# Expert FFN behind a graph layer: barrier at the program's end, a last quad of three tiles, identity transposes at the start

### What does this kernel compute?

```
x = x + relu(norm_adj @ (layernorm(x) @ W.T + b))    # 128 graphs of 128 tokens x 128 features
xf = layernorm(x);  H = gelu(xf @ W1 + b1)           # 128 -> 512
probs = softmax(H @ Wg + bg)                         # 8 experts
e = argmax(probs)                                    # one expert per token
out = x + probs[e] * (H @ Wd[e] + bd[e])             # 512 -> 128
```

### Which lines change?

The block is built without the DRAIN of GpSimd at its end. The last quad has three tiles instead of four, in loads, transposes, hidden layer, expert products, results and stores. In the bodies that have no quad left to normalize (the last ones), VectorE computes the probabilities ahead of the third result and adds the biases ahead of the fourth. TensorE does 8 transposes of the identity, then the first group's adjacency transposes, moved out of the first body, then 24 more transposes of the identity.

```diff
+def tiles_of(n):
+    return T - 1 if isinstance(n, int) and n == QUADS - 1 else T
...
+        self.tiles = T - 1 if self.fixed and unroll == UB and self.n == QUADS - 1 else T
+        self.cols = slice(0, self.tiles * P)
...
-        block = ctx.enter_context(nc.Block())
+        block = ctx.enter_context(nc.Block(no_gpsimd_drain=True))
...
-                for t in range(T):
+                for t in range(q.tiles):
                     if q.fixed:
                         pool.wait_ge(res_ok, T * q.n + t + 1)
...
+            def warm(n):
+                for i in range(n):
+                    pe.transpose(ps_g[:, 0:P], ident[:], ident[:])
...
-                if nxt and not two:
+                if nxt and not two and not (isinstance(k, int) and c == A_FIRST):
                     adj_transposes(nxt)
...
-                pe.matmul(ps_h[c % 2][:], w1_hi[:, w], yhat_hi[:, q.slot2], start=True, stop=False)
+                pe.matmul(ps_h[c % 2][:, q.cols], w1_hi[:, w], yhat_hi[:, q.slot2, q.cols], start=True, stop=False)
...
-                if prev:
+                if prev and prev.tiles == T:
                     expert(prev, 3, expert_column(pe, prev, 3))
...
+            warm(8)
+            adj_transposes(group(0, 0))
+            warm(24)
             phase_a(pe, body)
...
                 if far:
                     normalize_b(far)
+                if cur and not far:
+                    probability(cur)
                 if prev:
                     results(prev, 2)
+                if cur and not far:
+                    add_bias(cur)
+                if prev and prev.tiles == T:
                     results(prev, 3)
-                if cur:
+                if cur and far:
                     probability(cur)
                     add_bias(cur)
```

More of the change, by code:

```diff
@@ L387, in load_quads @@
                         sp.wait_ge(res_ok, T * (q.n - UB + 1))
-                        load_tiles(sp, q, range(T))
+                        load_tiles(sp, q, range(q.tiles))
                 for n in range(first + UB * trips, end):
                     sp.wait_ge(res_ok, T * (n - UB + 1))
-                    load_tiles(sp, quad(0, n), range(T))
+                    load_tiles(sp, quad(0, n), range(tiles_of(n)))
             load_quads(UB, EARLY_QUADS - 1)
@@ L503, in _ @@
             for s in range(UB):
-                pool.wait_ge(stored[s], 16 * T * len(range(s, QUADS, UB)))
+                pool.wait_ge(stored[s], 16 * sum(tiles_of(n) for n in range(s, QUADS, UB)))
         @block.tensor
@@ L633, in hidden_b @@
                 w = slice(c * P, (c + 1) * P)
-                pe.matmul(ps_h[c % 2][:], w1_hi[:, w], yhat_hi[:, q.slot2], start=True, stop=False)
-                pe.matmul(ps_h[c % 2][:], w1_hi[:, w], yhat_lo[:, q.slot2], start=False, stop=False)
-                pe.matmul(ps_h[c % 2][:], w1_lo[:, w], yhat_hi[:, q.slot2], start=False, stop=True
+                pe.matmul(ps_h[c % 2][:, q.cols], w1_hi[:, w], yhat_hi[:, q.slot2, q.cols], start=True, stop=False)
+                pe.matmul(ps_h[c % 2][:, q.cols], w1_hi[:, w], yhat_lo[:, q.slot2, q.cols], start=False, stop=False)
+                pe.matmul(ps_h[c % 2][:, q.cols], w1_lo[:, w], yhat_hi[:, q.slot2, q.cols], start=False, stop=True
                           ).then_inc(bh_ps, 1)
@@ L796, in yhat_copy @@
                 after(act, bh_ps, HC * (q.n - 1))
-                act.copy(yhat_hi[:, q.slot2], ps_x[:]).then_inc(yhi_sb, 1)
+                act.copy(yhat_hi[:, q.slot2, q.cols], ps_x[:, q.cols]).then_inc(yhi_sb, 1)
             def gelu_b(q, c):
@@ L801, in gelu_b @@
                 after(act, y_ps, T * (q.n - 1))
-                act.activation(hidden_q[:, q.slot2, c], ps_h[c % 2][:], ACT.Gelu, bias=b1_col[:, c:c + 1]
+                act.activation(hidden_q[:, q.slot2, c, q.cols], ps_h[c % 2][:, q.cols], ACT.Gelu, bias=b1_col[:, c:c + 1]
                                ).then_inc(bh_sb, 1)
@@ L813, in tanh @@
             def tanh(q):
-                act.wait_ge(b_load[q.slot], 16 * T * (q.nth + 1))
+                act.wait_ge(b_load[q.slot], 16 * (T * q.nth + q.tiles))
                 after(act, prob_ok, q.n)
@@ L1164, in normalize_b @@
             def normalize_b(q):
-                dve.wait_ge(b_load[q.slot], 16 * T * (q.nth + 1))
+                dve.wait_ge(b_load[q.slot], 16 * (T * q.nth + q.tiles))
                 after(dve, yt_ps, q.n)
-                for t in range(T):
+                for t in range(q.tiles):
                     r = rows_b[:, q.slot, t]
@@ L1174, in low_part @@
                 dve.wait_ge(yhi_sb, q.n + 1)
-                dve.tensor_tensor(yhat_lo[:, q.slot2], ps_x[:], yhat_hi[:, q.slot2].bitcast(F32), ALU.subtract
+                dve.tensor_tensor(yhat_lo[:, q.slot2, q.cols], ps_x[:, q.cols],
+                                  yhat_hi[:, q.slot2, q.cols].bitcast(F32), ALU.subtract
                                   ).then_inc(ylo_sb, 1)
```

### Where does the old version spend its time?

One profiled execution on the slowest core, in us unless ns is written; L12 is line 12 of the kernel. 1 busy time (PEld: TensorE's weight loads), 2 busy tenths in 40 slices (PEclk: granted clock), 3 DMA queues, 4 the chain that ended last, 5 costly groups with the idle time before them and its releaser, 6 DMA issues.

```text
span 510.4 us, 14556 instructions
## 1 busy us (share of the span) xinstructions
PE 474.5 (93%) x3329; PEld 393.6 (77%) x3330; DVE 420.6 (82%) x1958; ACT 342.5 (67%) x724; POOL 365.6 (72%) x408
## 2 busy tenths in 40 slices
PE   1799999999999999989999999999999999999970
PEld 1677787778777777768559999999999999999960
DVE  5899999999999999997868887778777777777650
ACT  2488898889888888879775555555555555555520
POOL 3445888888888888877677777777776656656761
PEclk9999999999999999999999999999999999999995
DMA  9349234423332332210354333333333222222110
GB/s 223 99 128 262 73 110 124 116 80 102 122 108 71 122 114 74 69 41 30 90 117 99 95 98 89 97 94 92 113 108 98 75 77 78 76 76 58 42 37 0
DMA packets 68983, 48.21 MB, mean 94 GB/s; under 512 B 9011, under 2 KB 64567, under 8 KB 68928
## 3 DMA queue, kind: packets, MB, share of 16 engines
q1 hardware_dynamic: 58976, 29.73, 23.3%
q0 software_dynamic: 8448, 17.52, 10.1%
q10 hardware_dynamic: 1504, 0.35, 0.4%
HBM read 29.42 MB, written 18.66 MB: 94 GB/s over the span
## 4 chain that ended last, share of the span: by engine, by line
PE 45%; POOL 35%; issue 13%; DVE 3%; DMA 1%; ACT 0%; POOLq 0%; DVEq 0%; SPq 0%; ACTq 0%
POOL table L457 18%; POOL pow_out L436 10%; PE ps_h L634 6%; PE ps_h L635 6%; PE ps_h L636 6%; PE ps_f L648 6%; PE ps_g L648 6%; PE ps_u L648 6%; PE ps_a L648 6%; POOL rows L441 6%; PE ps_x L623 3%; DMA adj_in<-in_adj_dram 1%; POOL rows L448 1%; POOL out_dram L485 1%; DVE bn L899 0%
## 5 line engine op out<-in xcount | busy, mean ns | idle before, releaser
L485 POOL DMA_INDIRECT out_dram<-result,token x136 | 134.8, 991 | 39.4 <-issue 32.0
L457 POOL DMA_INDIRECT table<-rows,index x128 | 131.6, 1028 | 35.2 <-issue 34.7
L802 ACT ACTIVATE hidden_q<-ps_h,b_col 128x512 f32<-128x512 f32 x136 | 93.1, 686 | 87.5 <-PE ps_h L636 87.5
L759 ACT ACTIVATE hidden<-ps_h,b_col 128x512 f32<-128x512 f32 x128 | 84.8, 689 | 3.5 <-PE ps_h L558 3.5
L634 PE MATMUL ps_h<-yhat_hi,w_hi 128*128 128x512 f32 x136 | 64.6, 475 | 0.3 <-ACT hidden_q L802 0.3
L556 PE MATMUL ps_h<-x2hat_hi,w_hi 128*128 128x512 f32 x128 | 59.5, 465 | 1.6 <-issue 0.8
L436 POOL TENSOR_TENSOR pow_out<-pow_in,minus_half 128x8 f32<-128x8 f32 x32 | 53.3, 1665 | 9.9 <-DVE pow_in L1009 9.9
L635 PE MATMUL ps_h<-yhat_lo,w_hi 128*128 128x512 f32 x136 | 53.6, 394 | 0.0
L636 PE MATMUL ps_h<-yhat_hi,w_lo 128*128 128x512 f32 x136 | 53.6, 394 | 0.0
L441 POOL TENSOR_TENSOR rows<-pow_in,minus_half 128x4 f32<-128x4 f32 x32 | 33.3, 1042 | 26.6 <-DVE pow_in L1009 26.6
L558 PE MATMUL ps_h<-x2hat_hi,w_lo 128*128 128x512 f32 x128 | 50.6, 395 | 0.0
(11 more groups left out here) (143 smaller groups left out, 1171.5 us busy)
## 6 DMA issues: line engine op xcount, KB each, us to landing
rows_b<-table SPq DMA_DIRECT2D x136, 69.5 KB
x_in<-in_x_dram SPq DMA_DIRECT2D x32, 256.0 KB, 3.2
adj_in<-in_adj_dram SPq DMA_DIRECT2D x32, 256.0 KB, 3.6
out_dram<-result,token POOLq DMA_INDIRECT x136, 2.3
wd_sb<-in_L_ffn_Wd_dram SPq DMA_DIRECT2D x4, 512.0 KB, 8.2
table<-rows,index POOLq DMA_INDIRECT x128, 2.7
table<-filler SPq DMA_DIRECT2D x9, 69.5 KB
bd_all<-in_L_ffn_bd_dram SPq DMA_DIRECT2D x1, 512.0 KB, 6.9
```

Source lines behind the costliest of these rows:

```text
L457: pool.indirect_dma_start(table, bass.IndirectOffsetOnAxis(ap=index[:, n % UR, t:t + 1], axis=0), rows[:, n % UR, t], None).then_inc(scatt ...
L485: pool.indirect_dma_start(out_rows, bass.IndirectOffsetOnAxis(ap=token[:, q.slot, t:t + 1], axis=0), result[:, q.slot, t], None, bounds_ch ...
L759: act.activation(hidden[:, c], ps_h[c % 2][:], ACT.Gelu, bias=b1_col[:, c:c + 1]).then_inc(h_sb, 1)
L802: act.activation(hidden_q[:, q.slot2, c], ps_h[c % 2][:], ACT.Gelu, bias=b1_col[:, c:c + 1]).then_inc(bh_sb, 1)
```

### How long did it take before?

| what | value |
|---|---|
| time, median of 3 | 512.76 us (512.26 to 513.06) |
| profiled execution: its own time | 512.19 us |
| profiled execution: span | 510.4 us |
| TensorE busy | 474.5 us, 93% |
| VectorE busy | 420.6 us, 82% |
| ScalarE busy | 342.5 us, 67% |
| GpSimd busy | 365.6 us, 72% |

### Faster or slower?

The edit saved 2.6% of the run time.

| what | before | after |
|---|---|---|
| time, median | 512.91 us (512.26 to 514.2, 4 runs) | 499.91 us (498.91 to 500.43, 4 runs) |
| ratio of the times, 95% interval | | 0.9741 (0.9717 to 0.9766) |
| profiled execution: its own time, span | 512.19, 510.4 us | 499.95, 498.2 us |
| last store's issue | 498.45 us | 495.49 us |
| from there to the end of the span | 11.95 us | 2.7 us |

A forecast was written before the change was run, and what follows sets the result against it. The prediction took GpSimd's stores to set the time at the program's end. From 512.76 us it subtracted 3.4 us for stores, 3.0 us for the DRAIN and 0.2 us for the start: about 506.2 us, range 503.0 to 509.2.

The forecast's parts named there:

- the DRAIN: End of GpSimd's program: removing this instruction saves about 3 us, an estimate that could be 1 to 6.
- The empty stretch: From 499.43 us to the span's end at 510.4 us: 11.0 us of landing, drain, barrier and program end, 8.9 without landing.
- The filler tile and the sooner probabilities: GpSimd's last stores: one store of 1.28 us goes, waits of 1.40 and 0.97 us close; 3.4 us saved.
- The identity transposes: Start of the kernel: a faster clock shortens TensorE's work, but VectorE's addition starts no earlier; 0 to 0.5 us gained.
- The way to the other side: Slower case: 24 transposes at 0.42 us each hold mix 5.2 us, the DRAIN's wait moves; 514.6 us, chance of slower 0.02.

### Why was the prediction wrong: the DRAIN was 9 us, not 3?

The main cause of the 13.0 us is the DRAIN, the instruction that the block put at the end of GpSimd's program. With that DRAIN alone put back, the changed kernel went from 499.91 to 508.45 us, and the time from the last store's issue to the end of the span from 2.7 to 11.8 us. The prediction put 1 to 6 us on it, 3 us as the likeliest; it is 9.1 us in the trace. That term was mis-sized by about 6 us, and this is the step that failed: the sum came to 506.2 us instead of 499.9 us.

- **The empty stretch.** The prediction counted 11.0 us without a record behind the last store's end, took the landing off, kept 8.9 us, and gave the DRAIN a third of it without a row that says so. It also took the 2.1 us of landing from the end of the store's instruction, while they count from its issue: 498.45 + 2.1 = 500.55 us leaves 9.9 us. Barrier and program end are small: after the change the last store lands near 497.7 us and the span ends 0.5 us later. So nearly all of the stretch was the DRAIN. A range that gave the DRAIN up to the 9.9 us that the rows left open would have reached down to 499.3 us and held the time.
- **The filler tile and the sooner probabilities.** The forecast was that the store of a tile without tokens goes and that two waits of GpSimd for VectorE close, so that the stores end near 496.0 us, 3.4 us earlier. They ended at 496.5 us (495.49 + 0.98), 2.96 us earlier, in an execution whose phase B ran some 0.6 us later than that of before. Counted from the first store of the third last quad to the last store, the time fell from 16.39 us (482.06 to 498.45) to 12.94 us (482.55 to 495.49), by 3.45 us: this term was right in size and in mechanism, and the waits of 1.40 and 0.97 us became 0.16 us each. With the probabilities and biases put back behind the fourth result the first wait returned with 1.41 us, the same count gave 14.20 us and the kernel took 501.12 us. That leaves about 2.2 us for the missing tile, which no run takes out by itself. The first of these stores in the kernel before:

```profile
482.06 0.99 POOL L485 DMA_INDIRECT out_dram<-result,token  x1 [0.48 <-DVE result L1213]
```

- **The identity transposes.** The forecast was 0 to 0.5 us of gain; without them the kernel took 500.01 us, so there is none that can be measured. The reason given held: VectorE's addition of the first group starts at 19.09 us, against 19.14 us before, although TensorE had finished its part 1.4 us earlier. That part is first in the kernel before, then after:

```profile
15.88 2.05 PE L537 MATMUL ps_u<-gnn_wt,mixed_t 128*128 128x128 f32 x8 [1.10 <-ACT gnn_wt L738]
```

```profile
15.44 1.13 PE L544 MATMUL ps_u<-gnn_wt,mixed_t 128*128 128x128 f32 x8 [2.10 <-ACT gnn_wt L753]
```

- **The clock afterwards.** The prediction did not name that the clock falls again. It was at 2.4 GHz early on, as the 24 transposes in 3.14 us show against 8 in 1.97 us. TensorE was then busy for 1.90 of 4.00 us from 12 to 16 us, and the granted clock was down at 0.50, which is 1.2 GHz, from 20 to 24 us. In this execution it was still down at 24.86 us, where the four transposes of the second normalization took 1.12 us; in six other executions with the identity transposes it was up again by then and they took 0.66 us, as they do without. So this loss is not one of the kernel in every execution. The granted clock is no witness ahead of its first change: in the kernel before it reads 1.00 from 12 to 16 us too, beside eight matmuls of 2.05 us at 11.66 us, and there the lengths decide. In the busy time by stretch of the kernel after (length, busy us of TensorE, its weight loads, VectorE, ScalarE and GpSimd with counts, granted clock, DMA share, GB/s):

```profile
12.00:16.00 4.00, 1.90 (x18) 1.69 (x17) 3.01 (x17) 1.72 (x4) 1.64 (x1) 1.00 0.99 238
16.00:20.00 4.00, 2.34 (x14) 2.18 (x13) 3.80 (x17) 1.52 (x5) 1.80 (x2) 0.69 0.00 2
20.00:24.00 4.00, 3.02 (x14) 2.50 (x12) 3.92 (x23) 2.50 (x7) 2.02 (x2) 0.50 0.44 131
```

- **The way to the other side.** The prediction's case for a slower kernel, 514.6 us, wanted 0.42 us for each of the 24 transposes and a DRAIN whose wait merely moves. The 24 took 3.14 us, at 0.13 us each, and ended some 2 us before the first mix, and the time behind the last store's issue fell from 11.95 to 2.7 us: no wait came in the DRAIN's place.

What the DRAIN waits for was followed further. It starts its work only when it comes: behind 10.24 us of other work on GpSimd, 9.4 us still followed to the end of the span. Its price depends on what GpSimd did since the DRAIN before: a second one in a row was free (508.43 us against 508.45 us with one), one behind three stores cost 0.2 us. Set against the number of indirect DMAs, the price is not proportional over the whole range:

| indirect DMAs since the DRAIN before | the DRAIN cost |
|---|---|
| 0 (start of the program) | 0.07 us |
| 3 | 0.2 us |
| 87 | 7.1 us |
| 176 | 8.9 us |
| 260 | 9.0 us |
| 263 | 9.1 us |

The rows of 176 and 260 are gaps that begin at the end of a store's instruction, so they may hold up to 1.2 us of its landing. An estimate from these rows, about 80 ns for each DMA up to a bound somewhat above a hundred of them, would fit all six, but no run lies between 87 and 176, and what bounds it was not tried. That it is the DMAs that count is not shown either: the time since the DRAIN before grows along with them, from first to last store some 4 us for the 3 and some 126 us for the 87, and a price by time would fit these two as well. It stays open, and nothing above hangs on it.

### What carries over to other kernels?

Where a kernel ends on GpSimd's indirect DMAs, look at the time from the last store's issue to the end of the span, take the landing off, and hold the remainder for the DRAIN until a run says otherwise. Here every store was waited for by its semaphore ahead of the DRAIN, so the data had landed before its 9 us began. Letting 10.24 us pass ahead of the DRAIN did not hide it. An earlier DRAIN takes over part of the price: one in the middle of phase B took 8.93 us, which GpSimd's slack took up, but the one at the end, 87 DMAs later, still cost 7.1 us; one right ahead of the last three stores left 0.2 us for the end, but held these stores up by 9.00 us, and the kernel took 509.73 us. So an earlier one would help only at a place where GpSimd has slack and little follows. Extra work that lifts TensorE's clock gained nothing here, because VectorE set the pace while the clock was up, and the clock had fallen again by 20 us.

### What did the runs show of the hardware that was not expected?

- The DRAIN of GpSimd took 9.1 us after 263 indirect DMAs, with no engine and no DMA at work in the trace. The Trainium skill, page "VectorE: DVE Perf Modes", section "The DRAIN you can't avoid", puts the DRAINs that the runtime adds in a program's preamble and postamble at about 12 ns on all five engines. The DRAIN here is another one, put at GpSimd's end by the program's own block, so its 9.1 us do not contradict that figure; but the figure does not carry over to it.
- Transposes alone lifted TensorE's clock: ahead of the 24 that ran at 0.13 us each (3.14 us over 24) the engine had done only 8 transposes of the identity, at 0.25 us each (1.97 us over 8), and 4 of an adjacency. In the six other executions with the same start the 24 took 3.65 to 4.13 us, and the first mix behind them 1.13 us, against 2.05 us without the identity transposes. The Trainium skill, page "TensorE: Matmul & The Clock Gate", section "Part 4: PE-mode transpose", with figures for bfloat16, says that transposes do not engage the full clock; the traces of these float32 transposes differ, and decide.
